# Mixture-of-experts stage with 136 instead of 144 tiles: a wait on a value made on the chip in place of an empty tile between experts

## What was changed

The tile count falls from 144 to 136: `dispatch` no longer adds one tile to each expert's count. It computes instead, for each tile, a count `lim` for the semaphore of the scatters of the other parity. For most tiles it is a count that the landing of scatter t - 3 reaches; for the first tile of an expert 16 is added, which the landing of scatter t - 1 reaches. VectorE loads `lim` of the tile into a register ahead of each copy of `y` (from tile 1 on) and waits until the semaphore has reached it. The base counts are a constant of 136 entries, loaded early as further columns of `jcol`.

```diff
@@ ahead_loads
-                  strict=([nt, nt], BF16), iota=([P, 2 * P], F32), tileno=([nt, E], BF16), jcol=([P, 2 * E], F32))
+                  strict=([nt, nt], BF16), iota=([P, 2 * P], F32), tileno=([nt, E], BF16), jcol=([P, 3 * E + 2 * nt], F32))
@@ dispatch
-    ntl = 2 * nt + 2 * E
+    ntl = 2 * nt + E
...
             link(sum_e(tiles[:], full[:]))
-
-            link(dve.tensor_scalar(tiles[:], tiles[:], 1.0, None, ALU.add))
             link(dve.tensor_tensor_scan(last[:], onesf[:], tiles[:], 0.0, ALU.mult, ALU.add))
...
             dve.tensor_scalar(slot[:], rel[:], float(P), jcol[:, 0:1], ALU.mult, ALU.add)
+            link(dve.tensor_scalar(ef[:], rel[:], 0.0, 16.0, ALU.is_equal, ALU.mult))
+            dve.tensor_tensor(lim[:], ef[:], jcol[:, 2 * E:], ALU.add)
             link(dve.tensor_scalar(o[:], rel[:], float(P), None, ALU.mult))
@@ experts
-    ntl = 2 * nt + 2 * E
+    ntl = 2 * nt + E
...
                     wait(dve, s_y, s)
                     wait(dve, s_sc[m], 8 * (s - 1 - m))
+                    if not isinstance(s, int) or s > 1:
+
+                        landed = dve.value_load(lim[0:1, bass.ds(s - 1, 1)], min_val=16, max_val=8 * ntl)
+                        dve.wait_ge(s_sc[1 - m], landed)
                     dve.tensor_copy(y[m][:], psY[:, 0:C]).then_inc(s_yc, 1)
@@ two_blocks_kernel
+            lim = sb(ctx, "lim", [P, 2 * nt + E], I32)
@@ constants
-        c_slotno=wide(i[:, None] + 128.0 * (np.arange(2 * E) % 2)[None], (P, 2 * E), np.float32),
+        c_slotno=np.concatenate([wide(i[:, None] + 128.0 * (np.arange(2 * E) % 2)[None], (P, 2 * E), np.float32),
+                                 wide(16.0 * np.maximum((np.arange(2 * nt + E) - 1) // 2, 1), (P, 2 * nt + E), np.float32)], 1),
```

More of the change, by code:

```diff
@@ L1820, in _, with dispatch @@
                 raise_x(b)
-def dispatch(nc, mask, ahead, s_out, ghl, first, past, slot, emap, nb):
+def dispatch(nc, mask, ahead, s_out, ghl, first, past, slot, emap, lim, nb):
     nt = nb * TT
-    ntl = 2 * nt + 2 * E
+    ntl = 2 * nt + E
     with ExitStack() as ctx:
@@ L1920, in _, with experts @@
             pool.tensor_tensor(ghl[:, 1, :, 0:P], rank[:], ghl[:, 0, :, 0:P], ALU.subtract).then_inc(s_rank, 1)
-def experts(nc, ident, ahead, ghl, first, past, slot, emap, ytab, out, nb):
+def experts(nc, ident, ahead, ghl, first, past, slot, emap, lim, ytab, out, nb):
     nt = nb * TT
-    ntl = 2 * nt + 2 * E
+    ntl = 2 * nt + E
     with ExitStack() as ctx:
@@ L2159, in two_blocks_kernel @@
             ghl = sb(ctx, "ghl", [nt, 2, E, P + 1], BF16)
[L2160 to L2163, removed]
+            first = sb(ctx, "first", [nt, 2 * nt + E])
+            past = sb(ctx, "past", [nt, 2 * nt + E])
+            slot = sb(ctx, "slot", [P, 2 * nt + E])
+            emap = sb(ctx, "emap", [P, 2 * nt + E], I32)
+            lim = sb(ctx, "lim", [P, 2 * nt + E], I32)
             with nc.semaphore("experts_ready") as s_out:
@@ L2168, in two_blocks_kernel @@
                 gate(nc, x_all, ident, ahead, mask, rows_sb, zeros, expert_tab, s_out, out, nb)
-                dispatch(nc, mask, ahead, s_out, ghl, first, past, slot, emap, nb)
-            experts(nc, ident, ahead, ghl, first, past, slot, emap, expert_tab, out, nb)
+                dispatch(nc, mask, ahead, s_out, ghl, first, past, slot, emap, lim, nb)
+            experts(nc, ident, ahead, ghl, first, past, slot, emap, lim, expert_tab, out, nb)
 def head_order():
```

## What the kernel has to compute

```python
logits = jnp.einsum('bsd,ed->bse', y, gate_w)
vals, idx = jax.lax.top_k(logits, 2)
w = jax.nn.softmax(vals, axis=-1)
w_full = jnp.einsum('bsk,bske->bse', w, jax.nn.one_hot(idx, 8, dtype=x.dtype))
up = jnp.einsum('bsd,end->bsen', y, W1)          # W1, W2: 8 x 352 x 128
gate = jnp.einsum('bsd,end->bsen', y, W2)
h = jax.nn.silu(up) * gate
out = jnp.einsum('bsen,emn->bsem', h, W3)        # W3: 8 x 128 x 352
return x + jnp.einsum('bsem,bse->bsm', out, w_full)
```

## The kernel as it stood

| What | Value |
|---|---|
| Median of 3 runs | 1726.03 us (1721.57 to 1727.01) |
| The profiled execution, its own time | 1718.55 us |
| Span of its trace | 1716.7 us |
| Busy over the span: TensorE, VectorE, ScalarE, GpSimd | 71%, 68%, 49%, 58% |
| Scatters (L2034, GpSimd) | 144, 236.7 us busy, 1644 ns each |
| Gathers (L2025, GpSimd) | 144, 141.9 us busy, 985 ns each |
| First and last scatter start | 1254.38 us, 1713.08 us |

### One profiled run, no edit

How to read it: one execution, slowest core, us unless ns; L and a number is a source line. 1 busy time by engine, 2 the same in 40 slices (tenths; PEclk the granted TensorE clock), 3 DMA queues, 4 the chain that set the end, 5 groups by cost and what they waited for, 6 DMA issues and landing times. The chain is left out here.

```text
span 1716.7 us, 35014 instructions
## 1 busy us (share of the span) xinstructions
PE 1226.1 (71%) x9530; PEld 728.2 (42%) x9531; DVE 1164.2 (68%) x3272; ACT 837.4 (49%) x2073; POOL 990.9 (58%) x1023
## 2 busy tenths in 40 slices
PE   2788788888777888584046366627099999999997
PEld 1334333433333433373035133327066655555555
DVE  2778687777666778386732499866866666666664
ACT  1567576766666677111212366634144444444443
POOL 1465455655454553241035399965268888888887
PEclk7899899999989999565568655655599999999999
DMA  4433333433322431362023200300423333333333
GB/s 112 144 82 92 73 105 90 96 88 93 77 71 77 95 96 62 116 222 73 0 85 73 68 26 25 118 6 24 181 38 41 42 42 43 41 41 42 41 43 40
DMA packets 88430, 125.49 MB, mean 73 GB/s; under 512 B 22434, under 2 KB 59106, under 8 KB 84242
## 3 DMA queue, kind: packets, MB, share of 16 engines
q0 software_dynamic: 41120, 45.22, 16.7%
q1 hardware_dynamic: 39170, 65.85, 11.5%
q10 hardware_dynamic: 8032, 12.93, 2.1%
HBM read 65.72 MB, written 57.68 MB: 72 GB/s over the span
## 5 line engine op out<-in xcount | busy, mean ns | idle before, releaser
L548 DVE TENSOR_REDUCE mx<-psS 128x2 f32<-128x768 f32 (+3 forms) x384 | 386.3, 1041 | 169.7 <-PE psS L441 169.0
L619 ACT ACTIVATE probs<-psE 128x512 f32<-128x512 f32 (+2 forms) x768 | 345.2, 523 | 162.4 <-PE psE L455 160.3
L344 POOL TENSOR_SCALAR_AFFINE_SELECT probs<-probs 128x512 f32<-128x512 f32 x256 | 162.1, 642 | 261.2 <-ACT probs L619 260.9
L2034 POOL DMA_INDIRECT out<-ex_y,ex_idx x144 | 236.7, 1644 | 47.5 <-issue 43.0
L455 PE MATMUL psE<-qop,kop 63*128 63x512 bf16 (+3 forms) x1024 | 195.5, 312 | 78.9 <-DVE rest L514 34.8
L467 PE MATMUL psY<-probs,vaug 128*32 128x512 f32 (+3 forms) x2048 | 180.8, 464 | 9.7 <-POOL probs L344 9.7
L2025 POOL DMA_INDIRECT ex_xg<-expert_tab,ex_idx x144 | 141.9, 985 | 66.0 <-issue 41.7
L2008 DVE SCALAR_TENSOR_TENSOR ex_h<-ex_psG,ex_w,ex_up 128x352 f32<-128x352 f32 x144 | 84.0, 584 | 106.1 <-PE ex_psG L2075 95.4
L441 PE MATMUL psS<-kop,qop 61*128 61x128 bf16 (+3 forms) x1024 | 141.8, 310 | 0.0
L2092 PE MATMUL ex_psY<-ah_w3s,ex_hT 128*128 (+1 forms) x864 | 133.2, 290 | 0.9 <-ACT ex_hT L2103 0.7
L455 PEld LDWEIGHTS psE<-qop,kop 63*128 63x128 bf16 x1024 | 65.1, 96 | 160.2 <-ACT probs L619 91.5
(11 more groups left out here) (318 smaller groups left out, 2524.6 us busy)
## 6 DMA issues: line engine op xcount, KB each, us to landing
y_scr<-ysb SPq DMA_DIRECT2D x64, 256.0 KB, 3.1
qkv_scr<-parts SPq DMA_DIRECT2D x32, 384.0 KB, 3.2
qop<-qkv_scr POOLq DMA_DIRECT2D x30, 192.0 KB, 4.4
kop<-qkv_scr POOLq DMA_DIRECT2D x30, 192.0 KB, 5.9
expert_tab<-table_rows SPq DMA_DIRECT2D x1, 4352.0 KB, 13.1
pj_num<-y_scr SPq DMA_DIRECT2D x16, 256.0 KB
pj_rec<-rec_scr SPq DMA_DIRECT2D x16, 256.0 KB
x_scr<-x_all ACTq DMA_DIRECT2D x16, 256.0 KB, 3.3
```

The lines of the kernel that those rows point to most:

```text
L344: pool.affine_select(diag, diag, [[0, HG], [1, P]], ALU.is_ge, 0.0, base=0, channel_multiplier=-1).then_inc(s_msk, 1)
L548: dve.tensor_reduce(out, src, AX, ALU.max).then_inc(s_su, 1)
L619: act.activation(probs[st % 2][j][:, 2 * p + h0:2 * p + h0 + nh, :].rearrange("p h q -> p (h q)"), ring_bank(st, k)[:, 0:nh * W[j]], ACT.E ...
L2034: pool.indirect_dma_start(out, bass.IndirectOffsetOnAxis(ap=idx[t % 8][:], axis=0), y[m][:], None, compute_op=ALU.add).then_inc(s_sc[m], 16)
```

## Expected

The prediction took GpSimd, alternating scatter and gather, to set the pace in the experts stage. 1726 - 26 (eight tiles) + 6 (seven neighbour waits) = 1706 us, 8 times in 10 between 1700 and 1715.

## Timing with the edit

Run time went down by 1.4%.

| | before | after |
|---|---|---|
| Median, us | 1723.8 (4 runs, 1719.12 to 1727.01) | 1698.95 (4 runs, 1693.32 to 1707.45) |
| Ratio after / before | | 0.9862, 95% interval 0.9813 to 0.9911 |
| Profiled execution, us (span of its trace) | 1718.55 (1716.7) | 1699.34 (1697.4) |
| First to last scatter start, us | 1254.38 to 1713.08: 458.70 | 1251.36 to 1693.67: 442.31 |

The ratio is a gain of 24 us (15 to 32). In the two traces 16.4 of the 19.3 us lie between the first and the last scatter. Another 1.8 us is the address arithmetic ahead of the stage (from its first instruction, on `di_full`, to the stage's first on VectorE, on `ex_after`: 21.60 us before and 19.78 us after); 1.5 us lies ahead of that, in code that the change does not touch, and 0.4 us went the other way, just ahead of the first scatter and behind the last.

The account below looks back on a forecast made before the run.

Parts of the forecast that it names:

- the tile count: Experts stage: eight of 144 tiles go, at about 3.2 us each on GpSimd, so the stage loses 26 us.
- The load of a register for each tile: VectorE, each tile: load and wait counted as nothing, since VectorE, 67% busy, has about 1 us a tile free.
- The price of a neighbour wait: First tile of seven experts: 4.06 us from scatter to scatter against 3.2, 0.85 us each, 6 us in all.
- their lead of about 3 us covers that, and TensorE regains it at 0.3 us a tile: Expert boundaries: other engines stand still some 3 us longer, but their lead covers it; no cost added.
- the way to a slower kernel that the forecast priced at 42 us: TensorE at 1.2 GHz for two tiles after seven boundaries: some 3 us more a tile, about 1748 us; slower 0.04.
- The address arithmetic: Ahead of the experts stage: its time was to stay within 1 us.

## Looking back

### Why the prediction was right, and where its terms were off

The forecast was 20 us less, to 1706 us (1700 to 1715); measured were 24 us less by the ratio, which from 1726.03 us gives 1702 us. The median of the changed kernel's own runs, 1698.95 us, lies 1 us below the range; it stands beside a median of before of 1723.8 us, 2 us lower than the one that the forecast started from.

**The main cause is the tile count, as predicted.** GpSimd issues gather and scatter by turns and sets the pace at 3.2 us a tile, so eight tiles less were to give 26 us. With eight tiles less alone, and nothing else of the change, the stage lost 26.3 us from first to last scatter and the kernel 29 us (ratio 0.9833). An empty tile was as dear as a full one: in the trace of before every interval between two scatters, but for the last four, lasted 3.18 to 3.30 us.

**The load of a register for each tile costs nothing on the path while GpSimd sets the pace, as predicted.** With the load and a wait that is nearly always met, scatters followed each other in 3.237 us on average against 3.242 before, the last four intervals aside, and the kernel took 0.2% longer. In these last four no gather is left and each copy waits for a landing; there the load is on the path, and they took 1.0 us more together. Missed was a consequence of the formula: the awaited count is kept at 16 or more, so tiles 1 and 2 wait for their neighbours too. That is nine waits and not seven, and 1.4 us.

**The price of a neighbour wait was right in size, 0.85 us forecast and 0.71 measured.** The scatter behind such a wait starts 3.94 us after the one before it on average, in place of 3.24, most of it the time to the landing. On this the Trainium skill, page "DMA: Bandwidth & Descriptors", section "Anatomy of one DMA — SWDGE (gpsimd) path", says that the semaphore cannot rise until the last byte is confirmed in the target memory; the trace agrees in so far as a scatter that keeps GpSimd for 1.6 us counts as landed only 3.3 us after its start.

**One step failed: "their lead of about 3 us covers that, and TensorE regains it at 0.3 us a tile".** It held only where TensorE's clock stayed up: at one of the seven boundaries TensorE stood for 2.4 us at a granted clock of 1.00 before and after, and the scatters went on at 3.19 us. Elsewhere it did not. The copy is held and not the scatter, so VectorE stops, and TensorE behind it for up to 2.4 us because its one buffer of results is full. At six of seven boundaries the granted clock then fell, to a mean of 0.50 to 0.65 in the next 4 us, part or all of it at the 1.2 GHz level; six matmuls took 1.65 us in place of 0.93, VectorE's next copies came late, and two or three tiles behind the boundary one or two further scatters were late, 5.6 us in all. On this the Trainium skill, page "TensorE: Matmul & The Clock Gate", section "What's actually happening", says that "the default state is throttled, and activity releases the throttle"; the trace agrees, since the clock fell after a pause and rose again under full work.

The evidence that ties the second late scatter to the clock: of fourteen boundaries in two kernels (the changed one, and one with 144 tiles and the same waits) the clock fell at twelve, each with a second late scatter; at the two where it stayed at 1.00 the pause was as long (2.2 and 2.4 us) and none followed. With the wait moved to SyncE, TensorE was not held and none followed at any boundary. The reverse happened three times: with no copy held, TensorE waited 1.5 to 1.9 us for a gather and the clock fell; twice no scatter came late, and once, in the changed kernel, one came 0.4 us late. So neither the hold nor the lower clock alone explains the late scatters: it takes the lead that the hold used up and the slower work behind it. This rests on what fell out differently within the runs; no run set the clock.

**So the way to a slower kernel that the forecast priced at 42 us was real in kind.** It took about one tile's work and not two tiles' at the lower level (two at one boundary), and the lead swallowed most: about 0.9 us a boundary at six of seven, and not 6.

**What made the total come out near the sum all the same** is in part luck, a gain that was not foreseen: with the holds, the other intervals between scatters are shorter, 3.209 us against 3.237 with eight tiles less alone, 3.2 us over 113 of them. It is the scatters themselves that got shorter, 1.612 us against 1.640. The traces show what went with this, though no run tried it: a scatter takes about 1.68 us where VectorE's instruction on `ex_oh` (0.34 us) begins just before it, and about 1.59 us elsewhere, and the holds moved VectorE out of that step. The 9.9 us that the change gave back, where 6 were predicted, divide up like this, against eight tiles less alone: 1.4 (tiles 1 and 2) + 4.9 (seven landings) + 5.6 (second late scatters) + 0.4 (one late scatter elsewhere) + 0.8 (the last four) - 3.2 = 9.9 us. The address arithmetic gave 1.8 us, not under 1. By the two traces that is -26.3 + 9.9 - 1.8 = -18 us from the change itself; the gain of 24 us by the ratio has an interval of 15 to 32, which holds the 18 as well as the 20 that were forecast.

### What to carry to other kernels

Price a unit of work by the engine that sets the pace, not by what the unit computes: a tile with no tokens cost as much as any. When a wait replaces it, ask which instruction holds it and which engines stand behind that instruction in order, and look at TensorE's granted clock right behind the pause. A wait moved to where nobody stalls can still win little if the hop that carries it is longer: here 4.2 us from scatter to scatter by way of SyncE against 3.94.

### What the runs showed of the hardware that was not expected

- A pause of TensorE of 2.0 to 2.4 us in a stretch at clock 1.00 was followed by the 1.2 GHz level at twelve of fourteen boundaries; after two pauses of the same kind it stayed at 1.00. It also fell after three pauses of 1.5 to 1.9 us away from the boundaries.
- Scatters come in two lengths, about 1.59 and 1.68 us, and which one comes goes with VectorE. Over the six traces VectorE's instruction on `ex_oh` began 0.09 to 0.16 us before a scatter 343 times, and 342 of these scatters were long; of the other 497 four were. Long ones were 81 of 144 before, 70 of 136 with eight tiles less, and 28 of 136 after. Two scatters from the trace after, a short one and a long one, each with the `ex_oh` ahead of it:

```profile
1343.38 0.34 DVE L1986 SCALAR_TENSOR_TENSOR ex_oh<-ah_iota,past,ex_after 64x128 bf16<-64x128 f32 x1
...
1343.85 1.60 POOL L2038 DMA_INDIRECT out<-ex_y,ex_idx  x1 [0.30 <-issue]
...
1346.91 0.34 DVE L1986 SCALAR_TENSOR_TENSOR ex_oh<-ah_iota,past,ex_after 64x128 bf16<-64x128 f32 x1
...
1347.05 1.68 POOL L2038 DMA_INDIRECT out<-ex_y,ex_idx  x1 [0.30 <-issue]
```

- VectorE's idle time ahead of a copy whose waits are all met is about 0.5 us with the register load (mostly 0.47 to 0.57), against 0.25 us on ScalarE for a like load.
